# Order and gates of 32 tile reloads between the gated products and the down projection of an attention and feed-forward layer

### What does this kernel compute?

```python
def _L0_ffn_ref(input, SU_ug, SU_dp, Wscale_ug, Wscale_dp, W_up, W_gate, W_down):
    x = input.reshape(-1, n)
    x = fwht(x * SU_ug) / SCALE
    x_up = x @ W_up.T * (Wscale_ug[:INTER] * SCALE)
    x_gate = x @ W_gate.T * (Wscale_ug[INTER:] * SCALE)
    x = jax.nn.silu(x_gate) * x_up
    x = fwht(x * SU_dp) / SCALE
    x = x @ W_down.T * (Wscale_dp * SCALE)
    return x.reshape(input.shape)
...
xn = _layernorm(x, axis=-1)
x = x + _L0_attn_ref(xn, ...) + _L0_ffn_ref(xn, ...)
```

### What was edited?

The reloads move ahead of the load of the column factors (`wsc`, 1 MB into `mx`). Before, that load was first in the queue and waited for the last up product and for VectorE's last use of it (`v_u`), so that nothing behind it could be issued before. Now the 32 reloads come in groups of four tiles. Each group waits for one gate product of the last step, the one that is the last to read the operand in whose place the four tiles go. For that the list of places is put into the order of these products, so the third, fourth and later groups of tiles have other places than before. The last two groups share the last gate product. The list of VectorE's pairs, their order and TensorE's waits are as they were. The column factors are loaded behind the reloads.

```diff
@@ -332,9 +332,11 @@
         zplace = [hreg[:, k * 1024:(k + 1) * 1024] for k in range(24)]
         zplace += [xq[:, k * 1024:(k + 1) * 1024] for k in range(10)]
-        rplace = [yq[:, k * 1024:(k + 1) * 1024] for k in (0, 1, 2, 3, 8, 9, 10, 11, 4, 5, 6, 7, 12, 13, 14, 15)]
+        rplace = [yq[:, k * 1024:(k + 1) * 1024] for k in (0, 1, 2, 3, 8, 9, 10, 11)]
+        rplace += [ropb[:, k * 1024:(k + 1) * 1024] for k in range(4)]
+        rplace += [yq[:, k * 1024:(k + 1) * 1024] for k in range(4, 8)]
         rplace += [xq[:, 12288 + k * 1024: 13312 + k * 1024] for k in range(4)]
-        rplace += [ropb[:, k * 1024:(k + 1) * 1024] for k in range(4)]
+        rplace += [yq[:, k * 1024:(k + 1) * 1024] for k in range(12, 16)]
         rplace += [lor[:, 2048 + k * 1024: 3072 + k * 1024] for k in range(4)]
         rplace += [ao[:, k * 1024:(k + 1) * 1024] for k in range(4)]
@@ -558,19 +560,17 @@
                 sy.dma_start(out=zscr_d[t * 128:(t + 1) * 128, :], in_=zplace[place]).then_inc(d_sp[t // 16], 16)
+            sy.wait_ge(d_sp[0], 256)
+            sy.wait_ge(d_sp[1], 256)
+            for k in range(16):
+                if k % 2 == 0:
+                    sy.wait_ge(t_g, 7 * NG - 7 + min(k // 2 + 1, 7))
+                for q in range(2):
+                    t = 16 * q + JORDER[k]
+                    sy.dma_start(out=zplace[34 + 2 * k + q], in_=zscr_d[t * 128:(t + 1) * 128, :]).then_inc(d_rl[k], 16)
             sy.wait_ge(t_u, 7 * NG)
             sy.wait_ge(v_u, 3 * NG)
             sy.dma_start(out=mx.bitcast(F32), in_=wsc_d).then_inc(d_wsc, 16)
-            sy.wait_ge(d_sp[0], 256)
-            sy.wait_ge(d_sp[1], 256)
-            for k in range(16):
-                if k == 0:
-                    sy.wait_ge(t_g, 7 * NG - 5)
-                if k == 4:
-                    sy.wait_ge(t_g, 7 * NG)
-                for q in range(2):
-                    t = 16 * q + JORDER[k]
-                    sy.dma_start(out=zplace[34 + 2 * k + q], in_=zscr_d[t * 128:(t + 1) * 128, :]).then_inc(d_rl[k], 16)
             sy.wait_ge(d_bs, 512)
             sy.wait_ge(v_z, 2 * NG)
```

### What did one profiled run look like?

The page is one execution under the profiler, slowest core; times in us unless marked ns, Lnnn a source line. Parts: engine busy times, 40 slices in busy tenths (PEclk is TensorE's granted clock), DMA queues, the critical chain, the costliest instruction groups (busy, mean ns, idle before and its releaser), DMA issues.

```text
span 2103.7 us, 30008 instructions; the slowest of 8 cores (2094.2 to 2103.7 us)
## 1 busy us (share of the span) xinstructions
PE 1999.5 (95%) x9960; PEld 934.8 (44%) x9960; DVE 1078.9 (51%) x1984; ACT 707.8 (34%) x1212; POOL 81.7 (4%) x155
## 2 busy tenths in 40 slices
PE   4888999999999999999999999999998599999998
PEld 2443454554554444444444444444443244444443
DVE  5674663654644547456566657655764892010101
ACT  4563555655654431333333333333333000000000
POOL 2000000000000000000000000000000000000000
PEclk9999999999999999999999999999999799999999
DMA  9333521322315369544466447544446746454561
GB/s 255 94 74 81 121 41 21 62 41 43 59 51 154 58 136 232 93 81 81 86 133 123 81 81 155 100 87 81 81 87 122 212 81 142 96 125 99 114 127 40
DMA packets 47557, 211.74 MB, mean 101 GB/s; under 512 B 5488, under 2 KB 5872, under 8 KB 27952
## 3 DMA queue, kind: packets, MB, share of 16 engines
q0 software_dynamic: 18944, 134.75, 36.2%
q1 hardware_dynamic: 28464, 75.07, 11.3%
HBM read 315.18 MB, written 29.36 MB: 164 GB/s over the span
## 4 chain that ended last, share of the span: by engine, by line
PE 89%; DVE 4%; issue 3%; DMA 2%; ACT 2%; SPq 0%; DVEq 0%; ACTq 0%
PE sc L835 29%; PE pj L706 12%; PE sc L946 11%; PE tv L835 8%; PE pj L698 7%; PE tv L946 5%; PE pj L946 5%; PE pj L799 3%; PE tv L736 2%; PE tv L747 2%; PE pj L908 1%; PE sc L722 1%; DMA yq<-zscr 1%; DMA yq<-xs 1%; PE pj L711 1%
## 5 line engine op out<-in xcount | busy, mean ns | idle before, releaser
L706 PE MATMUL pj<-hreg,war 128*128 128x512 bf16 x1280 | 292.6, 382 | 0.0
L706 PEld LDWEIGHTS pj<-hreg,war 128*128 128x128 bf16 x1280 | 122.9, 98 | 138.2 <-issue 4.7
L1070 DVE CUSTOM_DVE_ANT_0 sc<-sc,mx 128x640 f32<-128x640 f32 x128 | 106.4, 831 | 137.5 <-PE sc L724 137.5
L835 PE MATMUL sc<-yq,war 128*128 128x512 bf16 x768 | 176.2, 379 | 0.0
L1280 DVE TENSOR_TENSOR ao<-sc,mx 128x512 f32<-128x512 f32 x16 | 11.0, 689 | 322.1 <-PE sc L946 322.1
L698 PE MATMUL pj<-war,hreg 128*128 128x512 bf16 x768 | 173.6, 379 | 0.5 <-DVE xq L1034 0.5
L946 PE MATMUL sc<-war,hreg 128*128 128x512 bf16 x352 | 129.8, 384 | 0.0
L1203 DVE SCALAR_TENSOR_TENSOR tmp<-sc,wu_s,ao 128x512 bf16<-128x512 f32 x96 | 71.9, 749 | 110.1 <-ACT ao L1437 64.5
L835 PE MATMUL sc<-yq,mx 128*128 128x512 bf16 x512 | 121.4, 380 | 0.0
L835 PEld LDWEIGHTS sc<-yq,war 128*128 128x128 bf16 x768 | 75.0, 98 | 90.7
L946 PE MATMUL sc<-war,yq 128*128 128x512 bf16 x256 | 87.5, 383 | 27.4 <-DVE hreg L1222 27.4
(11 more groups left out here) (256 smaller groups left out, 3272.4 us busy)
## 6 DMA issues: line engine op xcount, KB each, us to landing
war<-wupT POOLq DMA_DIRECT2D x32, 1024.0 KB, 9.9
war<-wgT POOLq DMA_DIRECT2D x32, 1024.0 KB, 9.0
war<-wdT POOLq DMA_DIRECT2D x32, 1024.0 KB, 7.8
ao<-xs SPq DMA_DIRECT2D x8, 1024.0 KB, 11.9
war<-wqT POOLq DMA_DIRECT2D x8, 1024.0 KB, 9.0
hreg<-xs SPq DMA_DIRECT2D x8, 1024.0 KB, 10.0
war<-wkT POOLq DMA_DIRECT2D x8, 1024.0 KB, 15.0
war<-wvT POOLq DMA_DIRECT2D x8, 1024.0 KB, 9.0
```

The costliest lines, as they stand in the source:

```text
L706: t.matmul(bank, wslot(w)[:, d * 256 + (i % 2) * 128: d * 256 + (i % 2) * 128 + 128], h_at(seg, d), start=(d == 0), stop=False)
L835: mm = t.matmul(bank, left[:, d * 128:(d + 1) * 128], right[:, d * 512:(d + 1) * 512], start=(first and d == 0), stop=(d == 7), skip_group ...
L1070: v.tensor_tensor_reduce(psc[I % 2][:, 0:640], psc[I % 2][:, 0:640], mx[:, mc:mc + 640], -1.0, BIG, ALU.add, ALU.min, smax_s[:, (I % 2) * ...
```

### How fast was the old version?

| | |
|---|---|
| time, median of 3 executions | 2105.42 us (2105.2 to 2106.49) |
| the profiled execution | 2105.27 us, span of its slowest core (core 2) 2103.7 us |
| spans of cores 0, 1, 2, 3 | 2100.2, 2100.6, 2103.7, 2100.1 us |
| spans of cores 4, 5, 6, 7 | 2094.2, 2099.7, 2100.5, 2095.2 us |
| TensorE busy | 1999.5 us, 95% of the span |
| VectorE busy | 1078.9 us, 51% |
| ScalarE busy | 707.8 us, 34% |
| the chain that ended last | TensorE 89%, VectorE 4%, issue 3%, DMA 2%, ScalarE 2% |
| granted TensorE clock, 1625 to 1652 us | 0.50 of full |

### Faster or slower?

Faster: a run takes 0.52% less time than it did.

| | before | after |
|---|---|---|
| executions compared | 2105.2 to 2107.7 us | 2095.3, 2095.5 and 2095.7 us |
| ratio, with its 95% interval | | 0.9948 (0.993 to 0.9966) |
| spans of the cores, profiled execution | 2094.2 to 2103.7 us | 2089.7 to 2094.0 us |
| slowest core | core 2 | core 0 |

The change makes the kernel about 0.5% faster. Executions in which a die ran at a reduced clock, up to 2489 us long, are left out of all comparisons.

What follows compares the result with a forecast made beforehand. The prediction took TensorE to bound the kernel nearly everywhere, except a 27.42 us standstill until VectorE has its first tiles. It summed 2105.4 - 10.4 = 2095.0 us and predicted 2095.2 us, range 2092.5 to 2099.0.

Steps and rivals of the forecast that it cites:

- TensorE's gap is the place, and the end follows it one for one: TensorE stands still 27.42 us until VectorE has the first transformed tiles; the 10.6 us saved there is all on the path.
- The early pairs then run back to back, 1.41 us each: VectorE's four early pairs of reloaded tiles, before TensorE's first down matmul, end at 1630.3 instead of 1640.86 us, 10.6 us less.
- The tiles arrive in time because they start 7 us earlier, with 1 MB less ahead of them: The eight reloaded tiles of VectorE's early pairs land by about 1621 us, before VectorE asks, so no wait is left.
- The gates of four tiles and the new places: First four reloads go after the last step's first gate product, about 1604.9 us, the next four one product later.
- The clock's ramp costs the same: The clock still falls in TensorE's gap, which stays about 17 us long, so its ramp costs the same.
- Core 2 stays the measure: The other cores wait some microseconds less than core 2 but end 3 us or more earlier, so core 2 sets the time.
- The other side, tiles later than before through sharing: Reloads share DMA engines with down weights; fourth pair 5 us later, at 1644.5, would give 2110.5 us; chance of slower 0.02.

### Why was the prediction right?

The forecast was 2095.2 us and a range of 2092.5 to 2099.0 us. The kernel takes 2095.5 us, against 2105.4 us before, a ratio of 0.9948 (0.993 to 0.9966).

The main cause of the gain: the first eight reloaded tiles no longer stand in the queue behind a 1 MB load that waits for the last up product. They reach the DMA queues some 7 us earlier in the course of the kernel (core 2), in a stretch in which the DMA engines were nearly idle (53 GB/s before, 220 GB/s now), and ahead of the third 1 MB slot of down weights. On core 2 a tile took 20.5 us from issue to landing before and 5.6 us after. So VectorE no longer waits for tiles between the last step and the down projection. It had waited 6.6 to 10.3 us, by core. TensorE, which stands still until VectorE has the first group, stood still 23.7 to 27.4 us before and 16.8 to 17.0 us after.

Point by point:

- **TensorE's gap is the place, and the end follows it one for one: right on each core, with some luck in the total.** On core 2 the gap fell by 10.4 us, and from its end to the end of the span it took 451.6 us before and 450.8 us after (core 0: 452.1 and 451.9 us). On core 2 TensorE has no other wait behind it in either kernel. But a core reaches the gap some microseconds earlier or later from one execution to the next, and over the eight cores the gap fell by 8.6 us on average. The time fell by 9.9 us. That this lies so near to the gap of the one core that the forecast had used is in part luck.
- **The early pairs then run back to back, 1.41 us each: right.** In the trace after, the first starts at 1623.66 and the work behind the fourth at 1629.25, which is 5.6 us for four. On all eight cores the gap before less VectorE's waits for tiles was 17.0 to 17.3 us, so the most that each core could gain could be read before the change was made: it is the sum of these waits. The forecast itself worked out 10.6 us from four pairs, used 10.4 us in its sum and gave a time 10.2 us below; it explained neither step, and both are small beside its range.
- **The tiles arrive in time because they start 7 us earlier, with 1 MB less ahead of them: right in its outcome, incomplete in its cause.** With nothing changed but the order of the two loads the kernel took 2094.2 to 2096.1 us, so the new order is enough. It brings both the earlier start and the factors out of the way, and no run had the early start with the factors ahead, as their load has to wait for the last up product. But the 1 MB counts for little in the kernel's time. With the start put back to where it was and the factors still behind the tiles, five of the eight cores waited 4.9 to 7.8 us again, and the kernel took 2100.6 to 2102.3 us, 0.9988 of the kernel before (0.9978 to 0.9998). What made a late start costly was the down weights, which the forecast named only as a risk. In the kernel before, with two slots of weights held until the tiles had landed, and with start and factors untouched, the time was 2093.7 to 2095.6 us. There a tile landed in 5.6 to 7.8 us by core, behind the factors. With only the third slot put off by 10 us no wait was left either (2093.1 to 2098.1 us), and with only the fourth held a wait of 0.7 to 3.7 us stayed (2096.7 to 2100.5 us), of 6.6 to 10.3 us before. So the eight tiles were late through a collision with the third slot, issued at 1611.02 us on core 2, half a microsecond ahead of the factors, and then with the fourth, issued at 1621.23 us while tiles were still to come. The change avoids the collision by going first.
- **The gates of four tiles and the new places: rightly left out of the sum.** With them alone, and the factors again ahead, the ratio to before was 0.9999 (0.9989 to 1.0009). The first group gains one product, 1.7 us, on a start that was already early enough, and the later groups were never waited for.
- **The clock's ramp costs the same: nearly.** The granted clock is 0.50, the 1.2 GHz level, in the gap of both kernels, and 1.00, the 2.4 GHz level, before it. The matmuls that follow the gap begin at about 0.63 us each and go down to 0.38 us. Core 2 shows 11 such long ones before and 6 after, and core 0 after shows 12. From start to start a long one takes 0.43 us and a short one 0.22 us, so about 1 us comes and goes with the core (an estimate: 6 times 0.21 us). The Trainium skill, "TensorE: Matmul & The Clock Gate", part 1, says that the activity gate sets the clock either to half or to full rate, and the granted clock of 0.50 in the gap and 1.00 before it agrees.
- **Core 2 stays the measure: wrong.** With the DMA waits gone the cores ended closer together, 2089.7 to 2094.0 us instead of 2094.2 to 2103.7 us, and core 0 was last. The cores had differed in part by how long their tiles took, and the longest wait had been on the core that ended last. The profiled execution of the changed kernel shows core 2 at 2091.3 us, 12.4 us less than before, and core 0 at 2094.0 us, 6.2 us less. Core 0 gained 8.5 us in its gap, but reached it 2.6 us later than in the execution before; core 2 gained 10.4 us and reached it 1.2 us earlier. So the forecast took the gain of the wrong core, and the total came out near it all the same.
- **The other side, tiles later than before through sharing: did not happen.** In the stretch where the reloads now run, the DMA share was 0.25 before, which left room for them.

What remains: the 17 us of the gap are VectorE's own sums and differences, with no wait for a tile among them, so another order of these loads should not shorten them. No run tried.

Open: with a late start and no factors ahead, three cores had no wait and five had one, with the same program. How the DMA engines share such a moment was seen, but not why it goes one way or the other, as on all eight cores the first tile was issued about 0.6 us behind the weights. The Trainium skill, "DMA: Bandwidth & Descriptors", section on queues, rings and completion order, says that an engine takes turns between the queues that have work, a whole packet at a time. By even turns the tiles would be expected to move from the start. On the slowest core of that kernel they moved 0.08 MB, in 37 packets, in eight microseconds while the weights moved 0.95 MB, in 116 packets, so the measurement does not show even turns there. In the changed kernel, on core 2, the tiles and what else that queue carried moved 0.76 MB and the weights 0.81 MB in the same stretch.

### What carries over to other kernels?

When an engine waits for transfers at the seam of two stages, add up its waits by core before judging the change: here gap less waits was 17.0 to 17.3 us on every core, and the waits were what each core's gap lost. Look for the stretch just ahead of the seam in which the DMA engines are idle, and for what in a queue keeps a transfer from being issued there, such as a load with a later wait and no hurry. And look at the other queues: a transfer that isn't needed for a long time but is issued next to one that is needed at once can be put off instead, with the same gain. Here it was the third slot of weights: on core 2 it was issued at 1611.02 us, and the second slot was used up only at 1683.76 us, some 32 us after the first down matmul began.

### What did the runs show of the hardware that was not expected?

- Eight tiles of 256 KB, issued within 4 to 8 us, landed in very different times. The medians by core were 3.9 to 6.3 us with little beside them, 5.6 to 7.8 us right behind 1 MB on their own queue, 8.5 to 11.5 us beside 1 MB that had started about 0.6 us earlier on another queue, and 11.6 to 20.7 us with both, when the 1 MB on the other queue had started about a microsecond earlier. The neighbour on the other queue cost more than the one ahead on their own.
- The outcome of such a collision differed between cores that ran the same program at the same time: with nothing ahead on the tiles' own queue, three cores had no wait and five waited 4.9 to 7.8 us.
